# A two-layer RWKV block: eight loop turns written out, waits on constants

### Which function is being tuned?

```python
xn = layernorm(x); sx = shift(xn) - xn
t = tanh((xn + sx * maa_x) @ maa_w1)              # five branches of 32
xw, xk, xv, xr, xg = xn + sx * (maa_f + t_f @ maa_w2_f)
w = exp(-exp(decay + tanh(xw @ decay_w1) @ decay_w2))
r, k, v = xr @ Wr.T, xk @ Wk.T, xv @ Wv.T;  g = silu(xg @ Wg.T)
# for every token, per head, s is 16 x 16
out = r . (u * (k v^T) + s);  s = (k v^T) + w * s
x = x + groupnorm(out) * g @ Wo.T
xc = layernorm(x); sxc = shift(xc) - xc
rr = sigmoid((xc + sxc * fmaa_r) @ fWr.T)
kk = square(relu((xc + sxc * fmaa_k) @ fWk.T))
x = x + rr * (kk @ fWv.T)
```

### What does the change do?

All eight turns are written out on every engine. Each wait is on a number known when the program is built, each dynamic slice becomes a constant one. The signals that stood in for a turn before the first (`primed`, the `nop`s, `pass_gate`) go. The feed forward half is left out of the first turn together with the three memsets it read, and the next batch's front part out of the last. The first layer reads x directly, so the copy of x to the output goes. The work banks are handed round over one list of all jobs. The arithmetic that reaches the output is the same.

```diff
+N = LAYERS * B
+def turn_jobs(n):
+    after = n > 0
+    ahead = n + 1 < N
...
     def at(self, n, i):
-        return it * self.per + (n + self.primed)
+        return n * self.per + i
...
+        def source(n):
+            return (x_t if n < B else out_t)[n % B]
...
-            act.dma_start(xres[:], x_t[B - 1]).then_inc(xres_in.sem, 16)
-            for b in range(B - 1):
-                act.dma_start(out[b], x[b]).then_inc(home.sem, 16)
...
-            nc.vector.memset(xr2[:], 0.0).then_inc(xr2_ready.sem, 1)
-            nc.vector.memset(kk[:], 0.0).then_inc(kk_ready.sem, 1)
-            nc.vector.memset(gate[:], 0.0).then_inc(xk2_ready.sem, 1)
...
-            with dve.Fori(0, LAYERS) as layer:
-                with dve.Fori(0, B) as b:
-                    it = layer * B + b
+            for n in range(N):
+                after = n > 0
+                ahead = n + 1 < N
...
                     if c == CT - 1:
-                        gated(it, 0, bank(it, ("fv", 0)))
-                        gated(it, 1, bank(it, ("fv", 1)))
-                        statistics(it + 1)
+                        if after:
+                            gated(n - 1, 0)
+                            gated(n - 1, 1)
+                        if ahead:
+                            statistics(n + 1)
...
                         ygate(n, c - 1)
                         dve.wait_ge(gate_ready.sem, gate_ready.at(n, CT))
-                        shift_attention(it + 1)
+                        if ahead:
+                            shift_attention(n + 1)
                     group(n, GROUPS * c + 3)
...
+                if ahead:
+                    mix(n + 1, 0, CT + 2)
                 ynorm(n, CT - 1)
+                if ahead:
+                    mix(n + 1, CT + 2, CT + 3)
                 ygate(n, CT - 1)
...
-            with pe.Fori(0, LAYERS) as layer:
-                pe.wait_ge(bonus_ready.sem, layer * CT + CT)
-                with pe.Fori(0, B) as b:
+            for n in range(N):
+                pe.wait_ge(bonus_ready.sem, bonus_ready.at(n // B, CT))
...
-                    ffn_key(it, 2)
+                if after:
+                    ffn_key(n - 1, 2)
                 reduce(n, 2)
...
+                if ahead:
+                    pe.wait_ge(yn_ready.sem, yn_ready.at(n, CT - 1))
+                    pe.wait_ge(uv_ready.sem, uv_ready.at(n, CT))
+                    turn_attention(n + 1)
                 output(n, range(CT - 2), CT - 2)
                 reduce(n, 14)
                 output(n, range(CT - 2, CT - 1), CT - 1)
+                if ahead:
+                    hidden(n + 1)
+                    mixes(n + 1, 0, 2)
                 reduce(n, 15)
```

More of the change, by code:

```diff
@@ L36 @@
 NCONST = 5
+N = LAYERS * B
 WORK = 4
[L41 to L50, removed]
+def turn_jobs(n):
+    after = n > 0
+    ahead = n + 1 < N
+    jobs = [("w", n, 1), ("v", n, 1), ("k", n, 1), ("r", n, 1)]
+    if after:
+        jobs += [("fk", n - 1, 2), ("fk", n - 1, 3)] + [("fr", n - 1, t) for t in range(TT)]
+    jobs += [("w", n, 2), ("v", n, 2), ("k", n, 2), ("r", n, 2), ("g", n, 0)]
+    jobs += [("w", n, 3), ("v", n, 3), ("k", n, 3), ("r", n, 3), ("g", n, 1), ("g", n, 2)]
+    if after:
+        jobs += [("fv", n - 1, t) for t in range(TT)]
+    jobs += [("g", n, 3)] + [("wo", n, t) for t in range(TT)]
+    if ahead:
+        jobs += [("w", n + 1, 0)]
+    jobs += [("xc", n, c) for c in range(CT)]
+    if ahead:
+        jobs += [("v", n + 1, 0), ("k", n + 1, 0)]
+    jobs += [("fk", n, 0), ("fk", n, 1)]
+    if ahead:
+        jobs += [("r", n + 1, 0)]
+    return jobs
+JOBS = [("w", 0, 0), ("v", 0, 0), ("k", 0, 0), ("r", 0, 0)]
+for n in range(N):
+    JOBS += turn_jobs(n)
+JOBS += [("fk", N - 1, 2), ("fk", N - 1, 3)] + [("fv", N - 1, t) for t in range(TT)]
+INDEX = {job: i for i, job in enumerate(JOBS)}
 MIX_ORDER = [(f, c) for f in (BW, BV, BK) for c in range(CT)] + [(f, c) for c in range(CT) for f in (BR, BG)]
@@ L213, in build @@
         last_fr = flag("last_fr", TT)
[L214 to L228, removed]
@@ L245, in side_bank, with bank, take @@
+        def bank(job):
+            return work[INDEX[job] % WORK]
         def side_bank(job):
             return side[SIDE_BANK[job]]
[L248 to L259, removed]
+        def take(engine, job):
+            engine.wait_ge(full[INDEX[job] % WORK].sem, INDEX[job] // WORK + 1)
@@ L291, in _ @@
             load_attention(0)
+            load_f(0, WO)
             load_f(0, FK)
-            with sp.Fori(0, LAYERS) as layer:
-                with sp.Fori(0, B) as b:
-                    it = layer * B + b
[L296 to L305, removed]
-                        if j == 1:
[L307 to L312, removed]
+            sp.dma_start(vf[:], vectors_f[0]).then_inc(vectors_f_in.sem, 16)
@@ new lines, in _ @@
+            for n in range(N):
+                if n > 0:
+                    sp.wait_ge(xatt_ready.sem, xatt_ready.at(n - 1, TT))
+                    load_f(n - 1, FR)
+                for j in range(NGROUP):
+                    c, q = j // GROUPS, j % GROUPS
+                    if q == 0:
+                        sp.wait_ge(v_ready.sem, v_ready.at(n, c + 1))
+                    if n > 0:
+                        if j == 1:
+                            sp.wait_ge(xc_ready.sem, xc_ready.at(n - 1, CT))
+                        if j == SLOTS and n % B == 0:
+                            sp.wait_ge(xr2_ready.sem, xr2_ready.at(n - 1, CT))
+                            sp.dma_start(vf[:], vectors_f[n // B]).then_inc(vectors_f_in.sem, 16)
@@ L313, in _ @@
                         if j == GROUPS + 3:
-                            sp.wait_ge(relu_done.sem, relu_done.at(it, 2))
-                            pass_gate(sp)
-                            load_f(before, FV)
+                            sp.wait_ge(relu_done.sem, relu_done.at(n - 1, CT))
+                            load_f(n - 1, FV)
                         if j == 2 * GROUPS + 1:
-                            take(sp, it, ("fr", TT - 1))
-                            pass_gate(sp)
-                            load_f(layer, WO)
@@ L321, in _ @@
[L321 to L337, removed]
+                            take(sp, ("fr", n - 1, TT - 1))
+                            load_f(n, WO)
@@ new lines, in _ @@
+                    if j >= SLOTS:
+                        sp.wait_ge(reduced.sem, reduced.at(n, j - SLOTS + 1))
+                    for i in range(VG):
+                        sp.dma_start(ring[:, j % SLOTS, i], spread(c, VG * q + i)).then_inc(vb_in[j % SLOTS].sem, 16)
+                if n > 0:
+                    take(sp, ("fv", n - 1, TT - 1))
+                    load_f(n, FK)
+                if n == B - 1:
+                    sp.wait_ge(gate_ready.sem, gate_ready.at(n, CT))
+                    load_attention(1)
@@ L360, in leave_tile, with leave @@
-            def leave_tile(it, name, c, dst, done):
-                leave(it, (name, c), dst[:, c % 2], ACT.Identity, done)
-            def leave_gate(it, c):
-                leave(it, ("g", c), gate[:, c], ACT.Silu, gate_ready)
-            def normalise(it, half, src, dst):
-                act.wait_ge(offset_ready[half].sem, offset_ready[half].at(it, 1))
+            def leave(job, dst, func, done, **kw):
+                take(act, job)
+                nc.scalar.activation(dst, bank(job)[:], func, **kw).then_inc(done.sem, 1)
@@ new lines, in leave_w, with leave_tile, leave_gate @@
+            def leave_w(n, c):
+                leave(("w", n, c), wt[:, c % 2], ACT.Exp, exp_done, bias=va[:, TDECAY, c:c + 1])
+                act.wait_ge(exp_done.sem, exp_done.at(n, c + 1))
+                nc.scalar.activation(wt[:, c % 2], wt[:, c % 2], ACT.Exp, scale=-1.0).then_inc(w_ready.sem, 1)
+            def leave_tile(n, name, c, dst, done):
+                leave((name, n, c), dst[:, c % 2], ACT.Identity, done)
+            def leave_gate(n, c):
+                leave(("g", n, c), gate[:, c], ACT.Silu, gate_ready)
@@ L371, in normalise, with receptance @@
                                          bias=offset[:, half, t:t + 1]).then_inc(normed_ready[half].sem, 1)
-            def receptance(it):
+            def receptance(n):
                 for t in range(TT):
-                    nc.scalar.activation(rr[:, t], (work[BANK["fr", t]] if it is not None else last[t])[:],
-                                         ACT.Sigmoid).then_inc(rr_ready.sem, 1)
-            def ffn_key(it, c):
-                if it is None:
-                    it = LAYERS * B
-                    act.wait_ge(last_fk.sem, c - 1)
-                    nc.scalar.activation(kk[:, c], work[c - 2][:], ACT.Relu).then_inc(relu_done.sem, 1)
-                else:
-                    leave(it, ("fk", c), kk[:, c], ACT.Relu, relu_done)
-                act.wait_ge(relu_done.sem, relu_done.at(it, FK_ORDER.index(c) + 1))
+                    if n < N - 1:
+                        if t == 0:
```

(322 more changed lines are left out.)

607 lines of the change are left out of this document (193 added, 414 removed).

### What does the profiler show before the change?

One profiled execution on the slowest core, in us unless ns is written; L12 is line 12 of the kernel. 1 busy time (PEld: TensorE's weight loads), 2 busy tenths in 40 slices (PEclk: granted clock), 3 DMA queues, 4 the chain that ended last, 5 costly groups with the idle time before them and its releaser, 6 DMA issues.

```text
span 1900.4 us, 16154 instructions
## 1 busy us (share of the span) xinstructions
PE 1592.4 (84%) x4418; PEld 627.8 (33%) x4418; DVE 1734.9 (91%) x1966; ACT 544.0 (29%) x755; POOL 218.4 (11%) x168
## 2 busy tenths in 40 slices
PE   5898797887888888986989879788888888888699
PEld 2233342333333333332333334223333333333233
DVE  5999989999899988999889997999889999899982
ACT  2032231423223321332313223142223333132231
POOL 0011101110011100110001110111001110012000
PEclk9899898998999998998989989899899889898799
DMA  7355223551345413456135523455135641455611
GB/s 296 107 141 144 74 82 104 145 145 55 89 128 146 124 44 97 124 156 207 66 106 137 145 66 95 109 142 140 44 91 131 152 113 44 108 136 146 206 44 45
DMA packets 94593, 222.16 MB, mean 117 GB/s; under 512 B 7328, under 2 KB 7840, under 8 KB 88096
## 3 DMA queue, kind: packets, MB, share of 16 engines
q1 hardware_dynamic: 80144, 190.25, 36.3%
q10 hardware_dynamic: 14400, 31.46, 5.2%
HBM read 78.03 MB, written 12.58 MB: 48 GB/s over the span
## 4 chain that ended last, share of the span: by engine, by line
DVE 46%; issue 30%; PE 20%; DMA 2%; DVEq 1%; ACT 1%; SPq 0%; POOL 0%; ACTq 0%; POOLq 0%
DVE states L658 17%; DVE ring L667 10%; DVE ring L650 7%; PE work L810 5%; PE pbonus L885 4%; PE py L885 3%; PE py L895 2%; PE work L819 1%; DVE stats L694 1%; DVE stats L761 1%; DVE xr L685 1%; DVE rt L606 1%; PE py L918 1%; DVE xres L758 1%; DMA mw<-in_maa_w 1%
## 5 line engine op out<-in xcount | busy, mean ns | idle before, releaser
L658 DVE TENSOR_TENSOR_SCAN states<-wt,srow,ring 128x512 f32<-128x512 f32 x512 | 614.5, 1260 | 0.0
L650 DVE TENSOR_TENSOR ring<-ring,kt 128x1024 f32<-128x1024 f32 x256 | 300.7, 1214 | 30.9 <-issue 30.9
L558 POOL COPY states<-srow 128x4 f32<-128x4 f32 x128 | 190.3, 1487 | 1197.7 <-DVE ring L667 1195.0
L918 PE MATMUL py<-ring,cst 128*32 128x512 f32 x1024 | 166.7, 728 | 182.8 <-DVE ring L667 182.6
L667 DVE TENSOR_TENSOR ring<-states,rt 128x1024 f32<-128x1024 f32 x256 | 298.9, 1207 | 0.0
L810 PE MATMUL work<-xa,wa 128*128 128x512 f32 x264 | 145.1, 699 | 3.1 <-DVE xa L612 3.1
L810 PE MATMUL work<-mix_v,wa 128*128 128x512 f32 x264 | 123.6, 612 | 0.2 <-DVE mix_v L612 0.2
L810 PE MATMUL work<-mix_k,wa 128*128 128x512 f32 x264 | 122.3, 606 | 0.2 <-DVE mix_k L612 0.2
L819 PE MATMUL work<-wf,ya 128*128 128x512 f32 x256 | 119.8, 617 | 0.0
L819 PE MATMUL work<-wf,kk 128*128 128x512 f32 x256 | 117.6, 603 | 0.0
L918 PEld LDWEIGHTS py<-ring,cst 128*32 128x32 f32 x1024 | 21.4, 115 | 290.4 <-DVE ring L667 266.9
(11 more groups left out here) (112 smaller groups left out, 1906.6 us busy)
## 6 DMA issues: line engine op xcount, KB each, us to landing
ring<-vt SPq DMA_DIRECT2D x512, 256.0 KB
wf<-in_weights_f SPq DMA_DIRECT2D x35, 1024.0 KB, 9.8
wa<-in_weights_a SPq DMA_DIRECT2D x12, 1024.0 KB, 12.7
mix_k<-out ACTq DMA_DIRECT2D x8, 1024.0 KB, 11.5
out<-xres ACTq DMA_DIRECT2D x8, 1024.0 KB, 4.3
xres<-out ACTq DMA_DIRECT2D x8, 1024.0 KB, 5.2
mw<-in_maa_w SPq DMA_DIRECT2D x3, 1280.0 KB, 7.6
mix_k<-in_x ACTq DMA_DIRECT2D x1, 1024.0 KB, 6.5
```

What stands on the lines that cost most here:

```text
L558: nc.gpsimd.tensor_copy(states[:, :, 0], srow[:, c, VG * q:VG * q + VG]).then_inc(column_ready.sem, 1)
L650: nc.vector.tensor_tensor(part, part, kt[:, h:h + 1].broadcast_to([P, 2, T]), ALU.mult).then_inc(kv_done.sem, 1)
L658: nc.vector.tensor_tensor_scan(states[:, i, 1:], wt[:, h], ring[:, s, i], srow[:, c, VG * q + i:VG * q + i + 1], ALU.mult, ALU.add).then_i ...
L918: ins = nc.tensor.matmul(py[c % 2][Q * i:Q * (i + 1), :], cst[:, REDUCE, Q * q:Q * (q + 1)], ring[:, j % SLOTS, i], start=q == 0, stop=q = ...
```

### How fast was the old version?

| what | value |
|---|---|
| time, median of 3 runs | 1903.81 us (1902.74 to 1905.13) |
| span of the profiled execution | 1900.4 us |
| DVE busy | 1734.9 us (91%), 1966 instructions |
| PE busy | 1592.4 us (84%), 4418 instructions |
| ACT busy, POOL busy | 544.0 us (29%), 218.4 us (11%) |
| DVE busy of a 225 us stretch (330 to 555 us) | 213.2 us |
| same for PE | 189.6 us |
| DVE busy, 1800 to 1900 us | 55.7 us |
| PE busy, 1800 to 1900 us | 93.5 us |
| mean granted TensorE clock | 0.926 of full speed; 1.00 from 1800 us on |

### Did it help?

The edit saved 3.6% of the run time.

The median fell from 1903.28 us to 1833.51 us (four runs each). The ratio is 0.9637, with a 95% interval of 0.9623 to 0.965: 69.8 us less by the medians. The forecast was 1835.

The account below looks back on a forecast made before the run. VectorE was taken to set the pace in seven of eight turns, busy 213 us of 225. Savings of 36 (edges), 5 (first turn) and 28 (last turn) make 69 us, so 1903.8 - 69 = 1835 us, between 1823 and 1850.

Parts of the forecast that it names:

- the gaps at the loops' edges: Ahead of each turn's first product VectorE idles some 5.1 us; written out, 36 us together should go.
- First turn: Eight gating operations of VectorE at about 0.65 us each go, 5 us; memsets and copy of x give nothing.
- Last turn: Statistics, waits and other work for the absent next batch go: 29 us, less up to 3 for TensorE's clock; 28 taken.
- Up to the end of the last group: In the last turn VectorE loses statistics (3 us) and the wait for the next batch's norm and its shift (9.4 us).
- from there to the end of the last gate product: In the last turn the reduction's 4 us delay goes, and 11 of 12 us are left for the norms' chain.
- The term that failed: From gate product to last feed forward matmuls, 37.1 us: the absent batch's mixes and projections, about 12 us, go; some 25 remain.
- a lower clock: TensorE, now idle ahead of the last feed forward matmuls, may start them at a lower clock, costing up to 3 us.
- The rival, that straight code pays for being brought in: Two instruction-loading pauses of 5.1 us in each turn, 82 us in place of 36, giving 1917 us; chance of slower 0.03.

### Why was the prediction right, and where its terms were off?

The kernel's eight turns over batches and layers ran as loops on every engine; the change wrote them out and left unused work out of the first and the last turn. The time fell from 1903.3 to 1833.5 us; forecast was 1835, from 36 us for the gaps at the loops' edges, 5 for the first turn and 28 for the last.

**Main cause: VectorE's own loop edge.** VectorE sets the pace of the turns, and at each of the seven turn edges it stood idle 5.0 to 5.3 us with nothing to wait for, 35.9 us together. With the loops written out and all unused work kept, the kernel took 1862.9 us, 40 us less, and those gaps were gone. With the loops of VectorE alone written out it took 1862.4 us: the other engines' edges are hidden. With the loop over layers kept, and so one edge and nearly all register-computed waits, it took 1867.1 us and one gap of 5.0 us was left. The gap belongs to the edge, where the engine jumps back, and not to the waits on registers within the turns.

**The forecast of this term was 4 us short** (36 against 40). Only the idle time at the edges was counted. The profiles of the kernel before and of the one with only the loops written out show what else changed on VectorE: its waits fell by 38.6 us, of which 35.9 are the edges and 2.3 are fifteen waits of 0.15 us on its own statistics. These fifteen were gone with VectorE's loops alone written out and stayed where its waits went on comparing with registers. What is left is not steady. VectorE's waits for the mixes (products of TensorE that the next batch's blended inputs are built from) fell by 1.3 us in all. In one turn followed closely they gave 1.2 us, with TensorE's granted clock at 0.51 of full speed in that stretch before and 0.72 after; two other turns gave less than their edge. Between two profiles of kernels with the same work up to the last turn these waits differ by 4.9 us (52.2 and 47.3), so the last 1 or 2 us of the 40 have no source that is shown.

**First turn: 5 us forecast, about 6 measured.** Without its feed forward half on zeroes, the first turn reached its first residual statistics 5.7 us earlier than before, and 6.3 us earlier than the kernel with only the loops written out. In the trace before the eight gating operations take 5.4 us, 2.75 and 2.64 us from the start of each four to what follows. Shorter waits for the next batch's mixes give another 1.5 us (3.9 against 2.4). Nothing of the memsets and the copy of x is seen to be won, as forecast; the first group's products even begin 1.4 us later (67.9 against 66.5 us). That is in part variation, for with matmuls added in the last turn only they began at 66.9 us, and the first turn's gain was 6.7 us.

**Last turn: 28 us forecast, 24 to 25 measured.** From the first statistics on the residual in turn 7 to the end the kernel before needed 301.6 us and the changed kernel 271.5; less one edge of 5.1 us that is 25.0 us. Against the kernel with only the loops written out it is 24.2 us. Up to the end of the last group 13.0 us came where 12.4 were forecast, and from there to the end of the last gate product (the normed output times its gate, ahead of the output projection) 5.3 us where 5 were. The term that failed was the next stretch, to the last two feed forward key tiles: 37.1 us before, 25 forecast, 30.5 measured (1762.7 to 1793.2 us), so 6.6 us came where 12 were forecast. With the next batch's mixes and projections gone TensorE has idle spells of about 5 us there, and in three stretches its granted clock was 0.62, 0.50 and 0.50. In the first of them the last part of the output projection took 6.39 us where it took 3.60 at full clock before; the third is the start of the four key tiles, which took 16.55 us where as many matmuls at full clock take 13.9. The forecast had put a lower clock at up to 3 us and allowed 1. Extra matmuls in those spells held the clock at 1.00 over the output tile and the transposes; that cut the stretch from the gate product to the end by 3.7 us. So most of the miss of 5.5 us in this stretch is shown to be the clock. The keys, at 0.74 even then, still took 15.70 us, 1.8 us over 13.9, which is as much as the rest.

The Trainium skill, "TensorE: Matmul & The Clock Gate", Part 1, states that the array runs at half clock once it has been idle and returns to 2.4 GHz when busy. The trace agrees: behind the idle spells of 5.1 to 5.6 us the clock was 0.50 to 0.62, and with extra work in them 0.74 to 1.00.

**The rival, that straight code pays for being brought in, did not happen.** It would have shown as new idle time of VectorE with releaser "issue" inside the turns; there is none in any of the written-out kernels. That the sum came within 2 us is in part luck: the edges' term was some 4 us too small and the last turn's 3 to 4 too large, 40 + 6 + 24 = 70 against 36 + 5 + 28 = 69.

### What carries over to other kernels?

Look in the waits for idle time with releaser "issue" on the engine that sets the pace, as often as the loop turns: here its whole sum came back with that engine's loops alone written out, as the other engines were ahead of it at the edge. When filler work is left out of a tail, price what follows at the lower TensorE clock too, for the filler was also what kept the clock up.

### What did the runs show of the hardware?

- A loop edge of VectorE, with a body of some 245 instructions (1966 in eight turns, waits not counted), costs 5.0 to 5.3 us of idle time. Leaving the inner loop and jumping back in the outer one costs no more than one edge: 4.97 us ahead of the bonus tiles. With a body of four turns, some 980 instructions, the gap is 4.96 us: the price didn't grow with the length of the body.
- The Trainium skill, "Advanced Engine Details and Errata", Control Flow Timing, puts a compare-and-branch at about 108 ns; seven of them would be 0.8 us, an estimate from that page. The trace shows 35.9 us, so a branch at that price is a small part of the edge.
- The Trainium skill, "Advanced Engine Details and Errata", ISA Cache, states that an engine other than TensorE holds only two lines of 256 instructions. A jump back to code that is no longer held would fit the gap. No run here had a loop with a much shorter body, so this reading isn't shown.
- TensorE's loop edge shows no gap at the same place: it goes on from the receptance tile (`work<-xa,wa`) to the next turn's first matmul at 510.13 us without idle time. The loops of the four other engines cost nothing when they were kept.
- Fifteen waits of VectorE on its own statistics show 0.15 us of idle time each where their values are computed in registers, and none where they are constants.
- Twelve matmuls whose results nobody reads made the stretch from the last gate product to the end 3.7 us shorter.
